# x1 joined to the shared experts' sum in PSUM, seven rows per slot, and one VectorE sum of four rows in the last part

**Profile.** The page is one execution under the profiler, slowest core; times in us unless marked ns, Lnnn a source line. Parts: engine busy times, 40 slices in busy tenths (PEclk is TensorE's granted clock), DMA queues, the critical chain, the costliest instruction groups (busy, mean ns, idle before and its releaser), DMA issues. The chain is left out here.

```text
span 1802.3 us, 25465 instructions
## 1 busy us (share of the span) xinstructions
PE 1273.1 (71%) x5905; PEld 897.3 (50%) x5906; DVE 1461.0 (81%) x2756; ACT 866.3 (48%) x1722; POOL 1164.7 (65%) x790
## 2 busy tenths in 40 slices
PE   6557576757658557567666666656799999999782
PEld 2334344435435434444443444543577777777551
DVE  3899999999999999999999999953355555555597
ACT  4657466455655655646655645412233333333232
POOL 1646656569759848848956967846355555555698
PEclk9777788789779678678888967766899999999996
DMA  8012012013103202302301310239655555555676
GB/s 284 24 36 82 1 32 69 30 47 122 49 27 110 82 9 98 111 1 81 119 18 42 121 43 26 71 121 372 198 165 162 166 166 166 163 168 163 252 243 211
DMA packets 114665, 200.56 MB, mean 111 GB/s; under 512 B 16914, under 2 KB 76564, under 8 KB 114580
## 3 DMA queue, kind: packets, MB, share of 16 engines
q1 hardware_dynamic: 93556, 133.48, 24.1%
q0 software_dynamic: 21024, 66.09, 10.3%
HBM read 124.80 MB, written 74.71 MB: 111 GB/s over the span
## 5 line engine op out<-in xcount | busy, mean ns | idle before, releaser
L887 POOL TENSOR_TENSOR dbu<-dtu,bb 128x1024 f32<-128x1024 f32 x256 | 603.6, 2358 | 305.8 <-DVE hc L975 301.3
L966 DVE TENSOR_TENSOR_SCAN h<-da_ps,carry,dbu 128x512 f32<-128x512 f32 x512 | 627.2, 1266 | 32.3 <-ACT da_ps L811 25.5
L811 ACT ACTIVATE da_ps<-dt,a_neg 128x512 f32<-128x512 f32 x512 | 348.8, 681 | 331.9 <-DVE h L966 330.1
L703 PE MATMUL cb_ps<-bc,sel 128*128 128x512 bf16 x256 | 118.2, 462 | 403.8 <-DVE hc L975 403.8
L1410 POOL DMA_INDIRECT results<-g,place x224 | 214.9, 960 | 204.1 <-issue 124.5
L714 PE MATMUL y_ps<-identity,hc 128*128 128x128 f32 x2048 | 343.9, 324 | 0.0
L714 PEld LDWEIGHTS y_ps<-identity,hc 128*128 128x128 f32 x2048 | 308.6, 170 | 39.6 <-issue 24.7
L975 DVE TENSOR_TENSOR hc<-h,cb_ps 128x1024 f32<-128x1024 f32 x256 | 307.7, 1202 | 6.4 <-PE cb_ps L703 3.0
L703 PEld LDWEIGHTS cb_ps<-bc,sel 128*128 128x128 bf16 x256 | 26.4, 103 | 518.3 <-DVE hc L975 503.8
L1305 PE MATMUL ps<-wgu,gT 128*128 x896 | 234.0, 384 | 0.8 <-DVE gT L1525 0.8
L406 POOL DMA_INDIRECT expert_rows<-x,rows_at x192 | 193.9, 1010 | 60.3 <-issue 40.8
(11 more groups left out here) (174 smaller groups left out, 1808.1 us busy)
## 6 DMA issues: line engine op xcount, KB each, us to landing
xg<-expert_rows SPq DMA_DIRECT2D x224, 160.0 KB
bb<-b_rows SPq DMA_DIRECT2D x128, 256.0 KB, 3.3
wgu<-results SPq DMA_DIRECT2D x32, 768.0 KB, 4.4
wgu<-guT_d SPq DMA_DIRECT2D x8, 1024.0 KB
expert_rows<-pads POOLq DMA_DIRECT2D x2, 2560.0 KB, 10.5
xT<-xT_d SPq DMA_DIRECT2D x8, 512.0 KB, 4.0
xr<-x_d SPq DMA_DIRECT2D x8, 512.0 KB, 5.1
x_rows<-x SPq DMA_DIRECT2D x8, 512.0 KB
```

Of the source, the lines that this page charges most:

```text
L703: pe.matmul(cb_ps[:], sel[:, NST + n:NST + n + 1].to_broadcast([4 * BC, P]), bc3[:, par, :], start=True, stop=True).then_inc(cb_full, 1)
L811: act.activation(da_ps[:, m, :], dt[:, par, mt, :], ACT.Exp, scale=a_neg[:, mt, n:n + 1]).then_inc(da_full, 1)
L887: pool.tensor_tensor(dbu[:, s % 2], dtu[:, MH * half:MH * (half + 1), :], bb[:, n, :].unsqueeze(1).to_broadcast([P, MH, CH]), ALU.mult).th ...
L966: ve.tensor_tensor_scan(h[:, s % HR, m, :], da_ps[:, m, :], dbu[:, s % 2, m, :], carry[:, n, m0 + m:m0 + m + 1], ALU.mult, ALU.add).then_i ...
```

**Starting point.**

| what | value |
|---|---|
| median of 3 runs | 1801.44 us (1801.07 to 1801.52) |
| the profiled execution's own time | 1804.16 us |
| its span in the profile | 1802.3 us |
| granted TensorE clock, mean of the span | 0.834 |
| busy over the span: VectorE, TensorE, GpSimd, ScalarE | 81%, 71%, 65%, 48% |
| busy from 1740 to 1760 us: GpSimd, VectorE, TensorE, ScalarE | 19.38, 19.34, 18.30, 6.59 us of 20 |
| first and last L1417 (GpSimd, six rows to three) begin | 1693.08 us, 1790.82 us |

**Task.**

```python
shared_out = jax.nn.silu(x @ shared_gate_w.T) * (x @ shared_up_w.T) @ shared_down_w.T
...
out = jnp.einsum('teh,te->th', y, combine) + shared_out   # six weighted expert rows of each token
...
x = _layernorm(x + _L0_ffn_ref(x, ...), axis=-1)          # x is x1 here
```

**Change tried.** GpSimd keeps only the first of its two additions, and writes the three sums into the upper half of the slot. A slot has seven rows; the seventh holds x1 plus the shared expert's sum. TensorE adds x1 to that sum in PSUM, by multiplying the transposed x1 with the identity, and ScalarE copies PSUM into the seventh row (for the two early chunks into `xall` first). VectorE sums the four rows of the slot with one `tensor_reduce`. `product(c)` stands at group 4(c-2), `add_shared` is gone; `x1T` has two buffers; the output stores are issued by ScalarE after each `normalise`, and `ln_rstd` stands a step of four groups later in the order of GpSimd.

```diff
-        gb = wgu[:].rearrange("p e k n -> p (e k n)")[:, 0:GB * TOPK * D].rearrange("p (r k d) -> p r k d", r=GB, k=TOPK)
+        gb = wgu[:].rearrange("p e k n -> p (e k n)")[:, 0:GB * (TOPK + 1) * D].rearrange(
+            "p (r k d) -> p r k d", r=GB, k=TOPK + 1)
...
 # SyncE
-                wait(sp, added, 2 * (j - GB + 1))
-                sp.dma_start(gb[:, j % GB], res_d[j * P * TOPK:(j + 1) * P * TOPK].rearrange("(p k) d -> p k d", p=P)
+                wait(sp, added, j - GB + 1)
+                sp.dma_start(gb[:, j % GB, 0:TOPK], res_d[j * P * TOPK:(j + 1) * P * TOPK].rearrange("(p k) d -> p k d", p=P)
                              ).then_inc(gathered[j % GB], 16)
-            o_d = out.rearrange("(j p) d -> p j d", p=P)
-            for j in range(0, NT, GR):
-                sp.wait_ge(out_done, j + GR)
-                sp.dma_start(o_d[:, j:j + GR, :], xall[:, j:j + GR, :]).then_inc(s_out, 16)
...
 # TensorE, shared(c)
-                wait(pe, dn_added, c)
+                wait(pe, dn_copied, c)
                 for t in range(TS):
                     for half in range(HALVES):
                         mm = pe.matmul(dn_ps[:, t, :], sg[:, half, t * P:(t + 1) * P], sd[:, half, :],
-                                       start=(half == 0), stop=(half == HALVES - 1))
+                                       start=(half == 0), stop=False)
+
+                    for k in range(KD):
+                        mm = pe.matmul(dn_ps[:, t, k * P:(k + 1) * P], x1Ts[c % 2][:, k, t * P:(t + 1) * P], ident[:],
+                                       start=False, stop=(k == KD - 1))
                 mm.then_inc(dn_full, 1)
...
 # ScalarE
+            def late(c):
+
+                act.wait_ge(dn_full, c + 1)
+                wait(act, added, TS * (c + 1) - GB)
+                act.activation(base_rows(c), dn_ps[:], ACT.Copy).then_inc(dn_copied, 1)
 
             copies(EARLY)
-            done = EARLY
-            for g in range(NT // GR):
-                while done < min(GR // TS * (g + 1) + EARLY + 1, NCH):
-                    shared(done, done + 1 < NCH)
-                    done += 1
+            act.wait_ge(tg_full, NTILE)
+            for c in range(EARLY):
+
+                act.wait_ge(dn_copied, c + 1)
+                act.activation(base_rows(c), xall[:, c * TS:(c + 1) * TS, :], ACT.Copy).then_inc(based, 1)
+            for c in range(EARLY, NCH):
+                silus(c)
+                if c > EARLY:
+                    late(c - 1)
+                if c + 1 < NCH:
+                    copies(c + 1)
+                if c - 4 >= 0:
+                    normalise(c - 4)
+            late(NCH - 1)
+            for g in range(NCH - 4, NT // GR):
                 normalise(g)
...
 # GpSimd
-                pool.tensor_tensor(gb[:, j % GB, 0:TOPK // 2], gb[:, j % GB, 0:TOPK // 2], gb[:, j % GB, TOPK // 2:],
-                                   ALU.add).then_inc(thirds, 1)
-                pool.wait_ge(thirds, j + 1)
-                pool.tensor_tensor(gb[:, j % GB, 0], gb[:, j % GB, 0], gb[:, j % GB, 1], ALU.add).then_inc(halved, 1)
-                if j % GR == 2 and j > GR:
-                    ln_rstd(j // GR - 1)
-            ln_rstd(NT // GR - 1)
+                pool.tensor_tensor(gb[:, j % GB, TOPK // 2:TOPK], gb[:, j % GB, 0:TOPK // 2],
+                                   gb[:, j % GB, TOPK // 2:TOPK], ALU.add).then_inc(thirds, 1)
+
+                if j % GR == 2 and j > 2 * GR:
+                    ln_rstd(j // GR - 2)
+            for g in range(NT // GR - 2, NT // GR):
+                ln_rstd(g)
...
 # VectorE
-                if j % TS == 1 and j // TS + EARLY < NCH:
-                    product(j // TS + EARLY)
-                if j % TS == 3 and j // TS + EARLY < NCH:
-                    add_shared(j // TS + EARLY)
                 if j % TS == 0:
-                    ve.wait_ge(dn_added, j // TS + 1)
-                ve.wait_ge(halved, j + 1)
-                for k in (0, 2):
-                    if k > 0:
-                        ve.wait_ge(added, 2 * j + 1)
-                    ve.tensor_tensor(xall[:, j, :], xall[:, j, :], gb[:, j % GB, k, :], ALU.add).then_inc(added, 1)
-                ve.wait_ge(added, 2 * (j + 1))
+                    if j // TS + EARLY < NCH:
+                        product(j // TS + EARLY)
+                    if j // TS < EARLY:
+                        ve.wait_ge(based, j // TS + 1)
+                    else:
+                        ve.wait_ge(dn_copied, j // TS + 1)
+
+                ve.wait_ge(thirds, j + 1)
+                ve.tensor_reduce(xall[:, j, :], gb[:, j % GB, TOPK // 2:].rearrange("p k d -> p d k"), AX.X,
+                                 ALU.add).then_inc(added, 1)
+                ve.wait_ge(added, j + 1)
                 ve.bn_stats(stats[:, j, :], xall[:, j, :]).then_inc(ln_step, 1)
```

More of the change, by code:

```diff
@@ L1063, in experts @@
         xall = sb("xall", [P, NT, D])
+        x1Ts = [x1T, sb("x1T_other", [P, KD, CH])]
         tile_no = sb("tile_no", [P, 2])
@@ L1115, in experts @@
         dn_full = sem("dn_full")
-        dn_added = sem("dn_added")
+        dn_copied = sem("dn_copied")
+        based = sem("base_row_written")
         xg_landed = [sem(f"xg_landed{i}") for i in range(XR)]
@@ L1130, in experts @@
         thirds = sem("thirds_added")
-        halved = sem("halved")
         added = sem("added")
@@ L1264, in shared @@
                             mm = pe.matmul(gu_ps[:, half, a, :], sgu[:, half, k, a * EI:(a + 1) * EI],
-                                           x1T[:, k, :], start=(k == 0), stop=(k == KD - 1))
+                                           x1Ts[c % 2][:, k, :], start=(k == 0), stop=(k == KD - 1))
                         mm.then_inc(gu_full, 1)
@@ L1280, in _ @@
                 shared(c, c + 1 < EARLY)
-            pe.wait_ge(dn_added, EARLY)
+            pe.wait_ge(dn_copied, EARLY)
             pe.wait_ge(s_w, 16 * 2 * (E // 4))
@@ L1340, in copies, with silus @@
                     act.wait_ge(tr_full, KD * c + k + 1)
-                    wait(act, gu_full, 2 * HALVES * c)
-                    act.activation(x1T[:, k, :], px[:, k, :], ACT.Copy).then_inc(tr_done, 1)
-            def shared(c, another):
+                    wait(act, dn_full, c - 1)
+                    act.activation(x1Ts[c % 2][:, k, :], px[:, k, :], ACT.Copy).then_inc(tr_done, 1)
+            def silus(c):
                 for half in range(HALVES):
@@ L1350, in shared, with early, base_rows @@
                     act.activation(sg[:, half, :], gu_ps[:, half, 0, :], ACT.Silu).then_inc(sg_done, 1)
-                if another:
-                    copies(c + 1)
+            def early(c):
+                act.wait_ge(dn_full, c + 1)
+                act.activation(xall[:, c * TS:(c + 1) * TS, :], dn_ps[:], ACT.Copy).then_inc(dn_copied, 1)
+            def base_rows(c):
+                return gb[:, c * TS % GB:c * TS % GB + TS, TOPK, :]
             copies(0)
             for c in range(EARLY):
-                shared(c, c + 1 < EARLY)
-            act.wait_ge(dn_full, EARLY)
+                silus(c)
+                if c > 0:
+                    early(c - 1)
+                if c + 1 < EARLY:
+                    copies(c + 1)
+            early(EARLY - 1)
             def step(i, r):
@@ L1376, in normalise @@
                                    scale=rstd[:, j:j + 1]).then_inc(out_done, 1)
-            copies(EARLY)
-            done = EARLY
-            for g in range(NT // GR):
-                while done < min(GR // TS * (g + 1) + EARLY + 1, NCH):
-                    shared(done, done + 1 < NCH)
-                    done += 1
+                act.wait_ge(out_done, GR * (g + 1))
+                act.dma_start(o_d[:, g * GR:(g + 1) * GR, :], xall[:, g * GR:(g + 1) * GR, :]).then_inc(s_out, 16)
+            o_d = out.rearrange("(j p) d -> p j d", p=P)
+            def late(c):
+                act.wait_ge(dn_full, c + 1)
+                wait(act, added, TS * (c + 1) - GB)
+                act.activation(base_rows(c), dn_ps[:], ACT.Copy).then_inc(dn_copied, 1)
+            copies(EARLY)
+            act.wait_ge(tg_full, NTILE)
[3 more added lines that the diff above has]
+            for c in range(EARLY, NCH):
+                silus(c)
+                if c > EARLY:
+                    late(c - 1)
+                if c + 1 < NCH:
+                    copies(c + 1)
+                if c - 4 >= 0:
+                    normalise(c - 4)
+            late(NCH - 1)
+            for g in range(NCH - 4, NT // GR):
                 normalise(g)
@@ L1454, in product @@
                     ve.tensor_tensor(sg[:, half, :], sg[:, half, :], gu_ps[:, half, 1, :], ALU.mult).then_inc(hm_done, 1)
[L1456 to L1460, removed]
             C, N_, INC, EXC, V, BOTH, LE = (cnt[:, i, :] for i in range(7))
@@ L1500, in _ @@
                 product(c)
-                add_shared(c)
             ve.memset(half, -0.5)
```

**After the run.** The edit hardly moved the run time (-0.24%).

The kernel after takes 1797.18 us (median of 20 runs, 1795.66 to 1801.52), the kernel before 1802.04 us in 20 runs beside it: a ratio of 0.9976, with a 95% interval of 0.9970 to 0.9983, or 4.9 us less. The profiled execution took 1796.15 us, with a span of 1794.2 us and a mean granted clock of 0.834.

What follows compares the result with a forecast made beforehand. GpSimd was taken to pace the kernel before (12.8 us per four groups), with TensorE (12.8 us a chunk), then VectorE close behind. Last sum near 1792 us (slow reduction) or 1784 us (fast), weighed to 1797 us, range 1789 to 1804 us.

Steps and rivals of the forecast that it cites:

- the gain comes from taking the second addition off GpSimd: GpSimd sets the pace in the last part; without its second addition its own pace is near 2.3 us a group, not 3.2.
- TensorE's idle time before the first late product goes: At the start of the late chunks TensorE no longer idles, so the last product is expected near 1759.5 us.
- TensorE: 12.8 us a chunk: TensorE needs 7.03 + 1.04 + 3.72 us a chunk, plus about 1.04 for the eight identity products: 12.8 us.
- The last product near 1759.5 us: The last `product` on TensorE was expected near 1759.5 us, with 12 groups then left for VectorE to sum.
- slow case: VectorE's reduction of 1024 elements to 256 takes 1.9 us; last sum near 1792 us, 2 to 3 us earlier; held likelier.
- fast case: VectorE's reduction of 1024 elements to 256 takes 1.2 to 1.3 us; last sum near 1784 us, 10 us earlier.
- Twelve groups and two pairs of small operations make 32 us: After the last product, VectorE's 12 groups at about 2.5 us and two pairs of small operations take 32 us.
- The total: Whole kernel: 1797 us, range 1789 to 1804 us, the slow reduction held likelier and the fast one weighed in.
- The rival, a reduction that waits for GpSimd's additions: VectorE's reduction waits for GpSimd's additions: over 3.2 us a group, kernel ends near 1806 us; chance of slower 0.18.

**Why the prediction came out right, and where a step failed.**

The forecast was 1797 us, the measurement 1797.18 us. The main cause of the 4.9 us is twofold. The first late `product` no longer stands behind a group's sum: it ended 4.6 instead of 11.6 us after the issue of the first gather, and TensorE, the new pace of the part, started that much sooner. And GpSimd, which paced the kernel before with 12.83 us for four groups, no longer does, so the rest of the part can keep that lead: with both of its additions kept, but VectorE's two-input additions gone from beside it, it took 11.58 us. Neither is enough alone: with the product earlier in the kernel before, the kernel took 1801.33 us beside 1802.11 us, a difference inside its interval; with the product put back to its old place in the kernel after, it took 1802.93 us beside 1802.85 us.

*The step that failed: the gain comes from taking the second addition off GpSimd.* The prediction read GpSimd's 12.8 us for four groups as its own work and named the second addition, 0.8 to 0.93 us, as what the change takes away. But with that addition put back, and VectorE reducing three rows instead of four, the kernel took 1794.0 us, less than the kernel after. GpSimd's two additions took 1811 and 732 ns there, against 1942 and 845 ns before, and four groups took 11.58 us. Part of the old pace was time in which GpSimd and VectorE held each other up, and the prediction left it out: in the kernel before, 64 additions of VectorE took 874 ns on average, and the last two, with GpSimd idle, 0.44 us each; GpSimd's own first addition took 1.80 to 1.82 us when it started with no addition of VectorE under way, and 1.98 to 2.01 us otherwise. Moving the second addition into VectorE's strided reduction was a loss.

*What was not tried by itself.* No run puts a two-input addition of VectorE beside GpSimd's with all else equal. With the reduction came three more edits: the addition of the shared sum left VectorE (six operations of 1188 ns), ScalarE issues the stores, and GpSimd works out the layer norm's factor later. All of them stand in the kernel that took 1802.93 us, so they bring nothing without the earlier product. VectorE's own work was not the old pace in any case: an estimate from the rows of the kernel before is about 8.7 us for four groups (8 additions at 0.43, statistics at 0.43 + 0.18 for each group, the product 1.27, the shared sum 1.19, two small operations 0.33), where four groups took 12.83 us.

*TensorE's idle time before the first late product goes.* It did: the 7.0 us that it brought are more than the whole gain. The five chunks behind it took 0.8 us more than before the change, and what follows the last product 1.0 us more, with one group more left to sum.

*TensorE: 12.8 us a chunk.* Measured 13.23 us. The mis-sized term are the eight products with the identity: 1.04 us was taken from the eight transposes of the same shape, but each product is two instructions where a transpose is one, so they took 1.76 us (16 at 0.11 us in the chain of waits). With them left out the kernel took 1796.25 us, which by its interval is not told from the kernel after; in its trace the last product ended 3.8 us sooner (67.1 instead of 70.9 us after the first gather's issue). So they are on the path, but what VectorE does for each group lies close behind (11.5 us for four groups).

*The last product near 1759.5 us.* That is 70.7 us after the first gather's issue in the trace before; measured were 70.9 us. The date held by luck, because two misses nearly cancel: five chunks took 2.3 us more than at 12.8 us each, and the first late product ended 2.1 us sooner than that date and pace imply (4.6 us after the gather's issue, where 70.7 - 5 x 12.8 = 6.7 us).

*The reduction takes 1.9 us (slow case) or 1.2 to 1.3 us (fast case).* Measured 1912 ns; scaling the strided form of the same operation from 128 elements to 1024 was right. What costs is how the elements lie: 1195 ns with four neighbours to a sum, in the same number of sums. With neighbours the last sum ended 6.8 us sooner, counted from the first gather. The Trainium skill, page "VectorE: DVE Perf Modes", section "The perf-mode tier table", has `tensor_reduce` in the 1x mode alone, whatever the type and memory. One element a cycle is what the same page of the Trainium skill gives for that mode, in the section "Side-by-side: where the cycles go for N=2048 bf16"; with the page's clock of 0.96 GHz an estimate is 1.07 us for 1024 elements. The 1195 ns lie 12% above that, the 1912 ns 79%, and the measurement decides.

*Twelve groups and two pairs of small operations make 32 us.* Measured 29.7 us, from 1756.66 to 1786.39 us. A group took 2.45 to 2.6 us and the small operations 0.33 us a pair, not the 1.0 us that they took on average before: GpSimd was idle during both pairs of this stretch.

*The total.* If the reduction was slow the prediction had the last sum 2 to 3 us earlier (about 1799 us for the kernel), if it was fast 10 us earlier. It was slow, and yet the last sum ended 5.1 us earlier, since what follows the last product was over 2 us shorter than forecast. 1797 us was a weighted mean of the two cases, and that this miss led to it is luck, not a sign that the time of either case was right.

*The rival, a reduction that waits for GpSimd's additions.* It did not happen: the reduction kept 1.85 to 1.98 us, whether GpSimd was busy or idle.

**What to carry to other kernels.**

Before the work of a pacing engine is cut, compare the same operation's length beside a busy neighbour and alone: here four groups went from 12.83 to 11.58 us with GpSimd's additions all kept, once VectorE's additions with two SBUF inputs had gone. Folding an addition into a strided `tensor_reduce` is not free: the fourth row cost VectorE 0.89 us, more than GpSimd's addition that it replaced (0.85 us before, 0.73 us when VectorE's additions were gone). When an engine is about to become the new pace, look at what releases its first piece of work: an order of instructions that costs nothing in the old kernel (1801.33 against 1802.11 us) can be worth the whole gain in the new one (1802.93 against 1797.18 us).

**What the runs showed of the hardware that was not expected.**

- `tensor_reduce` over fp32, 256 sums: 1195 ns for four neighbours each, 1912 ns for four elements 1024 bytes apart, 1904 ns for 255 sums of four 1020 bytes apart, and 1019 ns for three elements 1024 bytes apart. From three to four rows the time goes up by 0.89 us, from four strided to four neighbouring it goes down by 0.72 us. Why the fourth strided element costs so much more than the first three stays open.
- An fp32 product with the identity as moving data, 128x128, is two instructions; a transpose of the same shape is one. Eight of each take 1.76 against 0.87 us.
- A pause of TensorE of 3.4 us was followed by a stretch with a mean granted clock of 0.65, and a pause of 5.3 us by one with 0.73, in which multiplications took up to twice their time (2.07 against 1.03 us for four). After a change that leaves TensorE as the pace, such a pause is paid for twice.
- A `tensor_scalar` of VectorE on 128x4 elements took 0.17 us with GpSimd idle, and up to 1.83 us beside an addition of GpSimd that took 1.81 us (kernel after), although it has one tensor as input.
